# A graph-attention and graph-convolution block on one core: the kernel-matrix chain taken batch by batch

## What was changed

The bank `rows` now holds one batch at a time: the first 256 columns its squares, the second its inverse norms. `spread_rows(p, 0)` follows the second mirror directly and `spread_rows(p, 1)` V's third chunk (in the last pair V's first and second chunks). Copying the squares, the distance, the clamp, the exponential, the cosine sum and the inverse norms are done for one batch and then for the other; the first batch's Gaussian sum moves from the next pair's y phase into the own pair. In the y phase the two mixes stand one by one between DVE's low parts of y. The arithmetic is the same; a half-size copy and a half-size inverse norm are issued twice.

```diff
-        rows = ctx.enter_context(nc.psum_tensor("rows", [P, GP, N], F32))
+        rows = ctx.enter_context(nc.psum_tensor("rows", [P, 2, N], F32))
...
-            def spread_squares(p, first=False):
...
-            def spread_norms(p):
...
+            def spread_rows(p, b, first=False):
+
+                if b == 0:
+                    if first:
+                        pe.wait_ge(S["c_inexact"], 2)
+                    after(pe, "sqb", GP, p - 1, GP)
+                    after(pe, "kl_sum", C, p - 1, C)
+                else:
+                    after(pe, "sqb", GP, p, 1)
+                    after(pe, "kl_sum", C, p, NC)
+                after(pe, "dg_g", C, p, NC * (b + 1))
+                for k in range(NC):
+                    column = sq[:, NC * b + k:NC * b + k + 1].to_broadcast([P, P])
+                    pe.transpose(rows[:, 0, k * P:(k + 1) * P], column, ident[:])
+                after(pe, "rn_ready", GP, p, b + 1)
+                for k in range(NC):
+                    column = rn[:, NC * b + k:NC * b + k + 1].to_broadcast([P, P])
+                    mm = pe.transpose(rows[:, 1, k * P:(k + 1) * P], column, ident[:])
+                mm.then_inc(S["mm_rows"], 1)
...
                 project_v(p, (0,), first)
                 mirror(p, 1)
-                project_v(p, (1,), first)
-                spread_squares(p, first)
-                project_v(p, (2,), first)
-                spread_norms(p)
+                spread_rows(p, 0, first)
+                project_v(p, (1, 2), first)
+                spread_rows(p, 1)
                 project_v(p, (3,), first)
...
                 project_v(LAST, (0,), False)
-                spread_squares(LAST)
+                spread_rows(LAST, 0)
                 project_v(LAST, (1,), False)
-                spread_norms(LAST)
+                spread_rows(LAST, 1)
                 project_v(LAST, (2, 3), False)
...
             def kernel_and_y(p):
                 q = p - 1
+                scale_g(q, 0)
                 split_y(p, L, (0, 1))
-                scale_g(q, 0)
-                split_y(p, L, (2,))
                 scale_g(q, 1)
-                split_y(p, L, (3,))
+                split_y(p, L, (2, 3))
...
-                split_hi(p, "mm_v", "v_lo", v[0], "v_hi", (0, 1))
-                copy_sq_rows(p)
+                split_hi(p, "mm_v", "v_lo", v[0], "v_hi", (0,))
+                copy_sq_rows(p, 0)
                 clamp_distance(p, 0)
+                split_hi(p, "mm_v", "v_lo", v[0], "v_hi", (1,))
+                gauss(p, 0)
+                split_hi(p, "mm_v", "v_lo", v[0], "v_hi", (2,))
+                copy_sq_rows(p, 1)
                 clamp_distance(p, 1)
-                split_hi(p, "mm_v", "v_lo", v[0], "v_hi", (2,))
-                gauss(p, 0)
-                gauss(p, 1)
                 split_hi(p, "mm_v", "v_lo", v[0], "v_hi", (3,))
                 halve(p + 1, "mm_t", lambda j: ring_bank("hT_lo", j))
+                gauss(p, 1)
...
             def last_pair():
...
-                copy_sq_rows(LAST)
-                for b in range(GP):
-                    clamp_distance(LAST, b)
-                    gauss(LAST, b)
+                copy_sq_rows(LAST, 0)
+                clamp_distance(LAST, 0)
+                gauss(LAST, 0)
                 split_hi(LAST, "mm_v", "v_lo", v[0], "v_hi", (1,))
+                copy_sq_rows(LAST, 1)
+                clamp_distance(LAST, 1)
+                gauss(LAST, 1)
...
             def kernel_and_y(p):
                 q = p - 1
                 split_y(p, L, (0,))
-                sum_gauss(q, 0)
+                sum_gauss(q, 1)
                 split_y(p, L, (1,))
-                sum_gauss(q, 1)
-                split_y(p, L, (2, 3))
                 mix(q, 0)
+                split_y(p, L, (2,))
                 mix(q, 1)
+                split_y(p, L, (3,))
...
                 mask_cosine(p, 1)
+                distance(p, 0)
+                sum_cosine(p, 0)
                 split_lo(p, "v_hi", "v_lo", v, "v_lo", (1,))
-                distance(p, 0)
+                sum_gauss(p, 0)
+                split_lo(p, "v_hi", "v_lo", v, "v_lo", (2,))
                 distance(p, 1)
-                split_lo(p, "v_hi", "v_lo", v, "v_lo", (2,))
-                sum_cosine(p)
+                sum_cosine(p, 1)
                 factor_l(p)
                 split_lo(p, "v_hi", "v_lo", v, "v_lo", (3,))
...
             def last_pair():
...
                 distance(LAST, 0)
-                distance(LAST, 1)
+                sum_cosine(LAST, 0)
                 shift(before, mv1, rs1, nm1, "rstd1", "norm1")
                 v_lo(1)
-                sum_cosine(LAST)
+                distance(LAST, 1)
+                sum_cosine(LAST, 1)
                 factor_l(LAST)
                 sum_gauss(LAST, 0)
...
-            def inverse_norms(p):
+            def inverse_norms(p, b):
```

More of the change, by code:

```diff
@@ L125, in adjacency_block @@
             mm_yl yl_hi yl_lo mm_yg yg_hi yg_lo mm_v v_hi v_lo
-            mm_q q_copied mm_s dg_l dg_g nrm_c rn_ready mm_bcl kl_mask kl_sum
-            mm_bcg sqb y_lin y_dist kg_exp kg_sum
+            mm_q q_copied mm_s dg_l dg_g nrm_c rn_ready mm_rows kl_mask kl_sum
+            sqb y_lin y_dist kg_exp kg_sum
             col_l col_g kg_scaled k_ready mm_kt kT_hi kT_lo
@@ L350, in mirror @@
                 mm.then_inc(S["mm_s"], 1)
[L352 to L356, removed]
-            def spread_squares(p, first=False):
[L359 to L363, removed]
-            def spread_norms(p):
-                after(pe, "sqb", 1, p, 1)
-                after(pe, "rn_ready", 1, p, 1)
-                spread(rn, "mm_bcl")
+            def spread_rows(p, b, first=False):
[16 more added lines that the diff above has]
+                mm.then_inc(S["mm_rows"], 1)
             def turn_k(q, bs=range(GP)):
@@ L538, in copy_q, with copy_sq_rows @@
                     act.activation(q_sb[:, c, :], GRAMS[c], ACT.Copy).then_inc(S["q_copied"], 1)
-            def copy_sq_rows(p):
-                after(act, "mm_bcg", 1, p, 1)
-                act.activation(sq_b[:], rows[:], ACT.Copy).then_inc(S["sqb"], 1)
+            def copy_sq_rows(p, b):
+                after(act, "mm_rows", GP, p, b + 1)
+                act.activation(sq_b[:, b, :], rows[:, 0, :], ACT.Copy).then_inc(S["sqb"], 1)
             def clamp_distance(q, b):
@@ L716, in mask_cosine, with sum_cosine @@
                 ins.then_inc(S["kl_mask"], 1)
[L718 to L723, removed]
+            def sum_cosine(p, b):
+                after(dve, "mm_rows", GP, p, b + 1)
+                after(dve, "sqb", GP, p, b + 1)
+                after(dve, "kl_mask", GP, p, b + 1)
+                for k in range(NC):
+                    c = NC * b + k
+                    dve.tensor_tensor_reduce(kl[b][:, k, :], kl[b][:, k, :], rows[:, 1, :], 1.0, 0.0,
                                              ALU.mult, ALU.add, sum_l[:, c:c + 1]).then_inc(S["kl_sum"], 1)
@@ L738, in distance @@
             def distance(q, b):
-                after(dve, "sqb", 1, q, 1)
+                after(dve, "sqb", GP, q, b + 1)
                 for k in range(NC):
@@ L995, in add_bias @@
                     pool.tensor_tensor(x1[:, c, :], x1[:, c, :], bias_b[:], ALU.add).then_inc(S["x1_bias"], 1)
-            def inverse_norms(p):
-                after(pool, "dg_l", C, p, C)
+            def inverse_norms(p, b):
+                at = slice(NC * b, NC * b + NC)
+                after(pool, "dg_l", C, p, NC * (b + 1))
                 standing_alone(pool)
[L1000 to L1003, removed]
+                pool.tensor_scalar(nrm2c[:, at], nrm2[:, at], 2.0 * EPS * EPS, None, ALU.max).then_inc(S["nrm_c"], 1)
+                after(pool, "nrm_c", GP, p, b + 1)
+                if b == 0:
+                    after(pool, "col_l", 4, p - 1, 4)
+                pool.tensor_tensor(rn[:, at], nrm2c[:, at], neg_half[:, at], ALU.pow).then_inc(S["rn_ready"], 1)
             def move_x(q, par):
@@ L1034, in one_pair @@
                     affine_h1(pool, q)
-                inverse_norms(p)
+                for b in range(GP):
+                    inverse_norms(p, b)
                 if not first:
@@ L1041, in last_pair @@
                 move_x(before, 0)
-                inverse_norms(LAST)
+                for b in range(GP):
+                    inverse_norms(LAST, b)
                 rstd(before, mv1, ve1, rs1, "var1", "rstd1")
```

## What the kernel has to compute

```python
h = relu(layernorm(x))
z_l, z_g, v = h @ W_lang.T, h @ W_grav.T, h @ W_V.T
zn  = z_l / max(norm(z_l), EPS)
A_l = max(zn @ zn.T, 0) * not_eye                  # cosine kernel
sq  = sum(z_g * z_g)                               # per row
d2  = max(sq + sq.T - 2 * z_g @ z_g.T, 0)
A_g = exp(-d2 / (2 * sigma * sigma)) * not_eye     # Gaussian kernel
K_l = A_l * adj / max(rowsum(A_l * adj), EPS)      # the same for K_g
K   = w_l * K_l + (1 - w_l) * K_g
x   = x + (K @ v) @ W_O.T
x   = x + einsum('bnf,nm->bmf', relu(layernorm(x)), adj * adj) + bias
```

## Where the time went without the edit

| | |
|---|---|
| median of 3 runs | 844.77 us (843.29 to 846.0) |
| the profiled execution's own time | 845.26 us |
| its span in the profile | 843.5 us |
| PE busy | 816.7 us (97%) |
| DVE busy | 614.9 us (73%) |
| ACT busy | 390.8 us (46%) |
| POOL busy | 254.6 us (30%) |
| chain of work that ended last | PE 94%, DVE 2%, ACT 2%, DMA 1%, issue 1% |

### One profiled run, no edit

The page is one execution under the profiler, slowest core; times in us unless marked ns, Lnnn a source line. Parts: engine busy times, 40 slices in busy tenths (PEclk is TensorE's granted clock), DMA queues, the critical chain, the costliest instruction groups (busy, mean ns, idle before and its releaser), DMA issues.

```text
span 843.5 us, 12589 instructions
## 1 busy us (share of the span) xinstructions
PE 816.7 (97%) x3965; PEld 675.6 (80%) x3965; DVE 614.9 (73%) x1678; ACT 390.8 (46%) x693; POOL 254.6 (30%) x293
## 2 busy tenths in 40 slices
PE   6999999999999999999999999999999999999974
PEld 5878888888888888888888888888888888888852
DVE  4564858777785868778686877778687777958466
ACT  3644455453536445354635544453644535364232
POOL 1002051342315143341515234241613433151124
PEclk9999999999999999999999999999999999999988
DMA  8011003030020203011030202002020301101002
GB/s 272 2 51 51 1 1 100 1 101 0 26 74 0 99 0 99 0 56 44 0 99 0 99 0 93 6 12 87 0 99 0 99 0 44 56 0 51 1 1 101
DMA packets 24147, 38.53 MB, mean 46 GB/s; under 512 B 2304, under 2 KB 6656, under 8 KB 24128
## 3 DMA queue, kind: packets, MB, share of 16 engines
q1 hardware_dynamic: 23984, 38.02, 13.5%
q0 software_dynamic: 144, 0.26, 0.1%
HBM read 21.50 MB, written 16.78 MB: 45 GB/s over the span
## 4 chain that ended last, share of the span: by engine, by line
PE 94%; DVE 2%; ACT 2%; DMA 1%; issue 1%; POOL 0%; SPq 0%; DVEq 0%; POOLq 0%
PE ring L250 38%; PE gram L250 23%; PE ring L320 9%; PE gram L320 5%; PE gram L322 4%; PE ring L322 4%; PE gram L348 3%; PE gram L300 2%; PE gram L377 2%; PE rows L355 2%; DMA kernels<-in_w_lang_t 1%; PE ring L300 1%; PE ring L270 0%; ACT h L522 0%; DVE st L684 0%
## 5 line engine op out<-in xcount | busy, mean ns | idle before, releaser
L538 ACT ACTIVATE q_sb<-gram 128x512 f32<-128x512 f32 x64 | 38.0, 594 | 161.6 <-PE gram L250 161.5
L250 PE MATMUL ring<-w_vo_hi,hT_hi 128*128 128x512 f32 x256 | 105.2, 411 | 0.0
L250 PE MATMUL ring<-w_vo_half,hT_lo 128*128 128x512 f32 x256 | 100.5, 393 | 0.0
L250 PE MATMUL ring<-w_vo_lo,hT_hi 128*128 128x512 f32 x256 | 100.4, 392 | 0.0
L662 DVE TENSOR_TENSOR v_lo<-ring,v_hi 128x512 fp32r<-128x512 f32 x64 | 44.2, 690 | 76.5 <-ACT v_hi L499 76.5
L250 PE MATMUL gram<-y_hi,hT_hi 128*128 128x512 f32 x256 | 99.8, 390 | 0.0
L250 PE MATMUL gram<-y_hi,hT_lo 128*128 128x512 f32 x256 | 99.8, 390 | 0.0
L250 PE MATMUL gram<-y_lo,hT_hi 128*128 128x512 f32 x256 | 99.7, 389 | 0.0
L788 DVE SCALAR_TENSOR_TENSOR h1s_lo<-h,h1s_hi 128x512 fp32r<-128x512 f32 x64 | 44.9, 704 | 49.1 <-POOL h L197 48.7
L979 POOL TENSOR_SCALAR c_ve<-mv 128x4 f32<-128x4 f32 (+1 forms) x17 | 4.5, 264 | 250.7 <-DVE mv L695 250.7
L499 ACT ACTIVATE y_hi<-ring 128x512 fp32r<-128x512 f32 x83 | 49.1, 591 | 64.8 <-PE ring L322 63.6
(11 more groups left out here) (176 smaller groups left out, 1939.7 us busy)
## 6 DMA issues: line engine op xcount, KB each, us to landing
x_in<-in_x SPq DMA_DIRECT2D x64, 256.0 KB, 2.9
out<-x SPq DMA_DIRECT2D x60, 256.0 KB, 2.0
kernels<-in_w_lang_t SPq DMA_DIRECT2D x4, 256.0 KB, 3.8
x<-in_w_grav_t SPq DMA_DIRECT2D x4, 256.0 KB, 8.1
x_in<-in_w_v SPq DMA_DIRECT2D x1, 1024.0 KB, 7.7
q_sb<-in_w_o_t SPq DMA_DIRECT2D x1, 1024.0 KB, 9.9
out<-x_in SPq DMA_DIRECT2D x4, 256.0 KB, 3.3
bias_b<-in_bias POOLq DMA_DIRECT2D x1, 256.0 KB, 7.3
```

Of the source, the lines that this page charges most:

```text
L250: mm = pe.matmul(dst, lhs(a, t), rhs(b, t), start=(t == 0 and (a, b) == passes[0]), stop=(t == terms - 1 and (a, b) == passes[-1]))
L538: act.activation(q_sb[:, c, :], GRAMS[c], ACT.Copy).then_inc(S["q_copied"], 1)
```

## Forecast, written ahead of the run

The prediction took the kernel as bound by TensorE, busy 97% of the span. It summed 1.4 us (last pair) and 0.5 us (loop) to 1.9 us, so 842.9 us, put at 842.7 with possible clock gain; range 840.3 to 844.9 us.

## Measured

The kernel now needs 1.4% more time.

The changed kernel takes 856.14 us (median, 855.23 to 859.32) against 844.77 us: a ratio of 1.0141, 95% interval 1.0123 to 1.0159. It is 11.4 us slower by the medians. The profiled execution has a span of 853.9 us against 843.5 us.

A forecast was written before the change was run, and what follows sets the result against it.

The forecast's parts named there:

- nearly all that the change reorders on the other engines lies off the path: Whole kernel: TensorE is busy 97% of the span, so moves on other engines would hardly count, except in the last pair.
- no new wait: Middle pairs: TensorE gets none, as the first batch's inverse norms are ready about a microsecond before the second mirror ends.
- TensorE waits for nothing: Loop over pairs: TensorE's list of waits has no entry; the one long wait touched is in the last pair, 5.3 us.
- The way named as the strongest to a slower time: Middle pairs: late inverse norms or cosine sum cost TensorE 0.3 us in each of 15, giving 847.9 us; slower 0.06.
- The small gain in the loop: Middle pairs: one stop fewer in V's products saves 0.03 us a pair, 0.5 us over 16 pairs.
- The gain in the last pair: V's second high part 1.5 us earlier, ahead of the second batch's clamp and exponential; TensorE's tail some 1.4 us earlier.
- the upside that the prediction had named: Last pair: a pause of 3.9 us instead of 5.27 may shorten TensorE's slow-clock stretch, worth up to 1.7 us.

## Afterwards

### Why the prediction was wrong

It forecast 842.7 us, a small gain on 844.8; the kernel takes 856.14 us and is slower.

**The main cause.** The change moves the first batch's Gaussian sum on VectorE (multiply by the mask, add up, three small operations) from the next pair's y phase (where TensorE multiplies the folded weights with h) into the own pair, between V's second and third low parts, where GpSimd adds the bias to 128x512 elements four times, 5.4 us in a row. Beside it the sum's two large instructions took 0.62 and 1.49 us instead of 0.42 each and the first small one 1.14 us instead of 0.17, each ending within 0.3 us behind the end of one of GpSimd's adds. The stretch from 1.4 to 3.6 us delays V's later low parts and the additions behind them in VectorE's order. With them comes late the `ring` bank, one of three PSUM banks that TensorE writes in turn: 14 waits for a low part, 8.6 us, and a second, mostly unlisted delay of 0.4 us in the pair that was looked at. A middle pair took 49.41 us on average instead of 48.40, and the loop 14.5 us more. With the sum alone put at the end of the pair a pair took 48.12 us and the kernel 838.3 us; with the sum left in place and GpSimd's bias add cut to one column a pair also took 48.12 us and the kernel 835.4 us. In the kernel before the change the same cut changed the loop by less than 1 us; that kernel got 3.8 us faster by it, in its last pair. So the cost is neither the sum's place by itself nor the bias add by itself, but the two side by side.

**The page on this.** The Trainium skill, page "SBUF — State Buffer", section "Who interferes with whom", says that VectorE's second read port is GpSimd's own, that a VectorE instruction with two inputs in SBUF contends with a GpSimd instruction that reads SBUF, and that whichever comes second waits until the first has ended, while one SBUF input outside the two-port modes does not contend. The trace agrees on both: kernel times mask (two SBUF inputs) went from 0.42 to 1.49 us, while the cosine sum, which reads its second input from PSUM, stood at 0.41 us beside the same bias add at 419.35. The small `tensor_scalar` of 128x2 elements was held up too, 1.14 us. It reads one input in SBUF; whether it ran in a two-port mode no run shows.

**The step that failed** was "nearly all that the change reorders on the other engines lies off the path", with "no new wait" for the loop: the loop was to gain 0.03 us a pair and lost 1.04. That TensorE waits for nothing was read rightly, but it says only that there is slack, not how much. V's last low part had about 0.6 us of it: it ended at 420.3, and TensorE needed its bank at 420.94. And the moved sum was given no price in the loop, neither its own 1.4 us nor what its new neighbour makes of it. The trace of before had the warning: in the y phase the sum's second instruction took 0.82 us and the small one 0.45 while GpSimd copied x beside it.

```profile
426.86 1.60 POOL L1011 COPY x<-x_in 128x512 f32<-128x512 f32 x2 [0.58 <-DMA out<-x]
427.17 0.82 DVE L750 CUSTOM_DVE_ANT_0 kernels<-kernels,mask 128x256 f32<-128x256 f32 x1
```


**The way named as the strongest to a slower time** was late inverse norms or a late cosine sum. Neither came: the transposes that spread squares and inverse norms over the rows follow the second mirror at once (415.75, 416.62, 416.84 us). What came late was V's low part, behind the moved sum.

**The small gain in the loop** was put at 0.03 us a pair, from one stop fewer in V's products. Without the collision the gain is 0.28 us a pair (48.40 to 48.12), and 0.26 us of that is another part of the change, which the prediction gave no value; what is left, 0.02 us, fits the forecast part. That other part is mixing the batches one by one in the y phase. Alone, in the kernel before the change, it gave 841.15 us against 844.66 and a pair of 48.14 us. The list of waits didn't show these 0.26 us, since they are spread over several short steps: only steps from one group of TensorE instructions to the next, laid beside another kernel's, do.

**The gain in the last pair** (V's second high part no longer behind the second batch's clamp and exponential) was right in its mechanism and too small. Counted from the last pair's first mirror (TensorE's transposes that complete the Gram matrices), V's second high part comes 1.57 us earlier (12.57 to 11.00 us; 1.5 was forecast), and TensorE's transposes of the mixed kernel 1.58 us earlier (1.4 forecast). The whole tail gained 4.7 us. Of the other 3.1 us, 1.0 lies in the products right behind these transposes and 1.3 in the last eight products, and both fall together with a change of the granted clock. The remaining 0.8 us lies behind the last addition, in the last store, and has no cause shown. These are stretches of before and then of after, behind the wait for the mixed kernel and in the last products (length, busy time with instructions of PE, PEld, DVE, ACT, POOL, then the granted clock as a share of 2.4 GHz, DMA share, GB/s).

```profile
811.60:818.00 6.40, 6.27 (x18) 4.96 (x19) 3.75 (x7) 3.79 (x7) 2.90 (x2) 0.50 0.00 0
...
835.60:838.60 3.00, 2.94 (x7) 2.39 (x8) 1.80 (x3) 0.00 (x0) 1.28 (x1) 0.51 0.55 193
```

```profile
825.10:829.10 4.00, 3.65 (x13) 2.65 (x14) 3.77 (x7) 3.81 (x7) 2.54 (x2) 0.60 0.00 0
...
848.10:850.20 2.10, 2.06 (x8) 1.43 (x8) 1.78 (x3) 0.00 (x0) 1.26 (x1) 1.00 0.44 159
```

Behind the transposes the lower level (1.2 GHz) held until 818.1 before, 6.5 us of work. After, it held for about 3.4 us: the granted clock is 0.50 from 826.0 to 829.0 and 1.00 from 825.1 to 825.6 and again from 829.5, so that this stretch reads 0.60 on average. This was the upside that the prediction had named, up to 1.7 us; it gave 1.0. The last products ran at the lower level before and at the full one after (there the lower level fell on the products ahead of them, from 843.1 to 845.7, which nothing waited for at once); that half wasn't foreseen. The clock's part was read from the traces, not tested by a run. The shorter tail itself came again: with the sum alone put late, whose last pair is the changed one, it took 49.1 us; with the mixes alone changed, whose last pair is the old one, 53.2 us. A tail 4.7 us shorter could not make up for 14.5 us in the loop.

### What to carry to other kernels

Before an instruction is moved on VectorE, look at what GpSimd does at the new place: an operation with two SBUF inputs took up to three and a half times as long beside GpSimd's add here (1.49 against 0.42 us), and one that read its second input from PSUM stayed at 0.41 us. An engine that waits for nothing still has only the slack that its nearest input has; write down, for each bank or buffer that is reused, when it came free and when it was needed, and compare it with what is moved ahead of it. A change made of many moves should be timed in parts: here one moved line cost 17.8 us (856.14 to 838.31) and the two mixes one by one were worth 3.5.

### What the runs showed of the hardware

- A VectorE `tensor_scalar` on 128x2 elements in SBUF waited out a GpSimd add of 128x512: 1.14 us instead of 0.17. A small operation can lose as much as a large one.
- The adds on GpSimd lengthened too, from 1.27 to 1.30 us each to 1.46 and 1.47 us beside the sum; four in a row took 5.40 us instead of 5.04 (5.03 with the sum moved away). So both engines lose.
- The same bias add had a price before the change as well, in the last pair: cut to one column it made the unchanged kernel 3.8 us faster.
- Short delays on TensorE that no wait is listed for (0.07, 0.08 and 0.1 us at three places of a pair) add up to 3.5 us over the kernel.
